# Two neighbouring steps change places in an attention and routing pipeline: ScalarE's copy of the first eight turned heads, and TensorE's turn of the second eight

**Profiler page.** One profiled execution on the slowest core, in us unless ns is written; L12 is line 12 of the kernel. 1 busy time (PEld: TensorE's weight loads), 2 busy tenths in 40 slices (PEclk: granted clock), 3 DMA queues, 4 the chain that ended last, 5 costly groups with the idle time before them and its releaser, 6 DMA issues.

```text
span 1566.9 us, 35047 instructions
## 1 busy us (share of the span) xinstructions
PE 1404.1 (90%) x9324; PEld 1147.9 (73%) x9324; DVE 1146.2 (73%) x3731; ACT 780.6 (50%) x2649; POOL 1001.1 (64%) x991
## 2 busy tenths in 40 slices
PE   3799999999999989999999997299999999999685
PEld 2578888888888778888888886277776777776453
DVE  2577878878788778788787875366777877655586
ACT  3456565565655645655646553044444444444453
POOL 3427777777777757777767665357777777777221
PEclk8799999999999999999999997599999999999798
DMA  8342332323323212122122129678777787785896
GB/s 284 110 131 73 103 115 84 116 87 101 114 84 111 92 54 81 67 73 78 54 78 70 61 74 281 201 216 245 235 224 233 238 239 242 236 241 153 339 420 250
DMA packets 182740, 246.40 MB, mean 157 GB/s; under 512 B 30732, under 2 KB 159321, under 8 KB 178148
## 3 DMA queue, kind: packets, MB, share of 16 engines
q1 hardware_dynamic: 149220, 169.97, 34.9%
q0 software_dynamic: 27648, 69.28, 12.0%
q10 hardware_dynamic: 5760, 5.87, 1.1%
HBM read 136.19 MB, written 117.19 MB: 162 GB/s over the span
## 4 chain that ended last, share of the span: by engine, by line
PE 55%; DVE 13%; issue 8%; POOL 8%; DMA 8%; ACT 6%; SPq 2%; POOLq 0%; DVEq 0%; ACTq 0%
PE bank_g L1660 8%; PE bank_c L620 7%; PE bank_d L756 7%; PE bank_y L1679 5%; PE bank_c L721 5%; PE bank_x L1642 5%; PE bank_d L745 4%; PE bank_e L620 3%; DMA results<-expert_out_scratch 3%; DMA expert_out_scratch<-y,target 3%; PE bank_c L701 2%; ACT q_work L852 2%; PE bank_a L620 2%; POOL expert_out_scratch L1601 2%; ACT stage_b L840 1%
## 5 line engine op out<-in xcount | busy, mean ns | idle before, releaser
L1601 POOL DMA_INDIRECT expert_out_scratch<-y,target x320 | 319.4, 998 | 126.5 <-issue 73.4
L565 POOL DMA_INDIRECT slot_scratch<-xrow x256 | 273.9, 1070 | 192.1 <-DVE xrow L1212 73.5
L852 ACT ACTIVATE q_work<-q_work 128x128 f32<-128x128 f32 x512 | 151.1, 299 | 129.3 <-DVE q_work L1050 129.2
L1660 PE MATMUL bank_g<-gu,x_turned 128*128 (+1 forms) x1408 | 195.4, 282 | 10.6 <-issue 6.3
L1719 ACT ACTIVATE x_turned<-bank_x 128x512 f32<-128x512 f32 x176 | 105.1, 597 | 189.7 <-PE bank_x L1642 178.0
L756 PE MATMUL bank_d<-wo_w,o2t 128*128 128x256 f32 x1536 | 193.4, 286 | 3.0 <-DVE o2t L969 3.0
L1660 PEld LDWEIGHTS bank_g<-gu,x_turned 128*128 128x128 f32 x1408 | 172.3, 193 | 25.5 <-issue 23.3
L756 PEld LDWEIGHTS bank_d<-wo_w,o2t 128*128 128x128 f32 x1536 | 187.6, 193 | 3.1 <-DVE o2t L969 3.1
L514 POOL TENSOR_TENSOR q_rs<-q_ve,minus_half 128x8 f32<-128x8 f32 x64 | 105.5, 1648 | 88.0 <-DVE q_ve L1040 87.6
L1827 DVE COPY y<-bank_y 128x512 f32<-128x512 f32 x160 | 110.6, 691 | 51.5 <-DMA expert_out_scratch<-y,target 40.1
L620 PE MATMUL bank_c<-wq_w,x1t 128*128 128x512 f32 x576 | 144.4, 396 | 3.6 <-DVE x1t L969 2.8
(11 more groups left out here) (253 smaller groups left out, 3186.9 us busy)
## 6 DMA issues: line engine op xcount, KB each, us to landing
x_rows<-slot_scratch SPq DMA_DIRECT2D x320, 136.0 KB
results<-expert_out_scratch SPq DMA_DIRECT2D x32, 1024.0 KB, 8.8
slot_scratch<-zeros SPq DMA_DIRECT2D x16, 816.0 KB, 4.5
dp<-in_down SPq DMA_DIRECT2D x161, 64.0 KB
slot_scratch<-zeros SPq DMA_DIRECT2D x8, 1088.0 KB, 8.4
gu<-in_gate_up SPq DMA_DIRECT2D x11, 768.0 KB, 9.9
expert_out_scratch<-y,target POOLq DMA_INDIRECT x320
token_row_scratch<-xrow SPq DMA_DIRECT2D x32, 136.0 KB, 1.8
```

Source lines behind the costliest of these rows:

```text
L565: nc.gpsimd.indirect_dma_start(out=slot_d[:, :], out_offset=bass.IndirectOffsetOnAxis(ap=xrow[slot][:, SLOT8 + k:SLOT8 + k + 1].bitcast(U3 ...
L852: last = nc.scalar.activation(q2s[:, h, :], q2[:, h, :], ACT.Square, accum_out=q2_ss[:, h:h + 1])
L1601: nc.gpsimd.indirect_dma_start(out=y_d[:, :], out_offset=bass.IndirectOffsetOnAxis(ap=target[n % 8][:, j:j + 1], axis=0), in_=y[s % 4][:, ...
L1660: mm = nc.tensor.matmul(bank_g[:, s % 2, j * P:(j + 1) * P], xt[s % 2][:, j, c, :], w, start=(c == 0), stop=(c == C - 1))
```

**Old kernel.**

| | before |
|---|---|
| median of three runs | 1583.57 us |
| profiled execution: its own time, its span | 1568.64 us, 1566.9 us |
| busy over the span: TensorE matmul | 1404.1 us (90%) |
| busy over the span: VectorE | 1146.2 us (73%) |
| busy over the span: GpSimd | 1001.1 us (64%) |
| busy over the span: ScalarE | 780.6 us (50%) |
| TensorE busy from 100 to 1000 us, at a granted clock of 0.98 | 850.32 us of 900 |

**Computes.**

```python
x = _layernorm(x + _L0_attn_ref(x, qkv, o_proj, gamma, beta))
# _L0_xattn_ref
q = (hidden_states @ Wq + bq).reshape(b, s, NH, HD).transpose(0, 2, 1, 3)
k = (encoder_hidden_states @ Wk + bk).reshape(b, se, NKV, HD).transpose(0, 2, 1, 3)
...
q = _rmsnorm(q, qn_w)
k = _rmsnorm(k, kn_w)
scores = jnp.einsum('bhsd,bhed->bhse', q, k) * scale
probs = jax.nn.softmax(scores + attention_mask[:, None, :, :], axis=-1)
out = jnp.einsum('bhse,bhed->bhsd', probs, v)
...
x = _layernorm(x + _L0_xattn_ref(x, ctx, mask, ...))
# _L0_ffn_ref
logits = x @ gate_w.T
topv, topi = jax.lax.top_k(logits, 8)
...
x = _layernorm(x + _L0_ffn_ref(x, ...))
```

**Modification.** On TensorE the second `query_transpose` of tile d moves ahead of `route_score` of tile f. On ScalarE the copy of the first half's turned heads moves ahead of the copy of the turned rows. In the program of ScalarE the next step begins right behind, so that tile c there is tile d for TensorE's next step, and tile e there is tile f.

```diff
@@ TensorE, step
                 at(d, query_transpose, 0)
                 at_slot(f, x2_transpose)
                 at(b, self_transpose)
+                at(d, query_transpose, 1)
                 at(f, route_score)
-                at(d, query_transpose, 1)
                 at(d, key_transpose)
                 at(b, self_score)
                 at(e, cross_attend, 1)
@@ ScalarE, step
                 at(c, square_keys)
                 at(d, cross_out_high, 0)
                 at(a, copy_uw)
+                at(c, copy_queries, 0)
                 at(e, copy_x2)
-                at(c, copy_queries, 0)
```

**After the run.** The edit hardly moved the run time (+0.35%).

The change makes the kernel a little slower. The median is 1582.83 us (34 runs, 1577.73 to 1590.32) against 1578.65 us (34 runs, 1568.49 to 1589.13) before; the ratio is 1.0035, with a 95% interval of 1.0023 to 1.0048, which on 1578.65 us is 5.5 us (3.6 to 7.6). The ratio is that of the means, 1583.65 and 1578.08 us; the medians lie 4.2 us apart. Forecast were 1594.5 us and a loss of 11 us: the right side, twice the size. The measured loss of 0.35% falls into the class "within 0.5%", which the forecast gave 0.27. The 1582.83 us lie inside the forecast's range (1582 to 1602), but by luck: the range was built on the 1583.57 us of three runs, and the same kernel has a median of 1578.65 us in 34.

What follows compares the result with a forecast made beforehand. The prediction took TensorE to bound the attention phase. 20 steps at 0.47 us and 10 at 0.15 gave a loss of 11 us, 0.7%, hence 1594.5 us, with a range of 1582 to 1602.

Steps and rivals of the forecast that it cites:

- TensorE sets the pace and has no gap later in the step: Attention phase: TensorE bounds it, and entering the rest of the step 0.45 to 0.5 us late is not absorbed.
- the two short waits become one longer one: TensorE before the second eight heads: idles some 0.73 us in one piece instead of 0.58 in two, losing 0.15.
- The step that failed: Turn of the keys: waits for VectorE's logits copy, starting near 519.6 instead of 519.16; 20 steps at 0.47 us.
- The discount for GpSimd: Turn of the keys: already waits for GpSimd in about a third of the steps; 10 steps at only 0.15 us.
- The way to the other side: Keys not stalled, earlier second copy starts masking and softmax 0.4 us sooner in 30 steps: about 1573 us; faster-class chance 0.06.

**Why the forecast had the right side and twice the size.**

**The main cause.** The change slows the kernel because the routing scores now stand right ahead of the turn of the keys on TensorE. Both use the same PSUM bank, and the keys may not be written before VectorE has copied the logits out. In the first half of the pipeline TensorE waits 0.41 us for that copy in every step (5.8 us in 14 waits), and the keys start 4.05 us after the first eight heads. Before, GpSimd's scaled keys held them until 3.76 or 3.83, in turn from step to step; they are ready at 3.72 with the change too, so the price is the 0.25 us, on average, by which the logits let them start later than GpSimd did. The step grows from 28.02 to 28.28 us. The proof is a square of four kernels: with 0.5 us of other TensorE work (the self scores) moved between scores and keys, the kernel with the change takes 27.82 us a step and the one without it 27.83. The changed kernel then ran at a ratio of 0.9972 to the kernel before, where the change alone ran at 1.0035.

**That TensorE sets the pace and has no gap later in the step: right.** The keys come 0.29 and 0.22 us later in the two kinds of step, and the step grows by 0.26. Nothing of it is absorbed or added.

**That the two short waits become one longer one, costing 0.15 us: the wait right, the cost wrong.** It is there, 0.68 us in place of 0.32 and 0.26. But it does not delay: from the first eight heads TensorE reaches the end of heads and scores 0.16 us sooner with the one wait than with the two (read at the self scores, in the two kernels where these come next: 3.47 against 3.63 us). A wait's length in the list is not its price. With ScalarE's half alone TensorE waits about 1.0 us for the turned rows in each step, 0.4 us more than the two old waits together, and the step stays at 28.02 us.

**The step that failed: the price of 0.47 us in 20 steps, for keys that start later behind the logits.** The mechanism was right and its size was not: the term measures 0.26 us. The forecast took 1.05 us from the start of the second eight heads to the start of the keys as TensorE's work. It was 0.93 us of work (so in the changed kernel, from these heads to the scores) and the other 0.12 a wait for GpSimd, which in the old kernel scaled the keys until 0.05 us before they were turned. The row that told it was in the same timeline, on the weight load: 0.20 us idle, released by GpSimd. The old kernel already paid some 0.18 us a step there; that is what it gained when only the self scores were moved ahead of the keys (27.83 against 28.02 us). The forecast carried the 0.12 us over into the new order, where TensorE does not wait for GpSimd at that place: it put the scores 1.06 us behind the second eight heads, where 0.93 was measured, and, mostly through that, the keys at 4.2 us after the first heads, where 4.05 was measured. This makes 0.15 of the 0.21 us between 0.47 and 0.26. The rest is the rounding up of its own difference of 0.44 us (519.6 less 519.16), and that it looked at one step only, one in which the old keys start at 3.76 and not at 3.83.

**The discount for GpSimd: right in kind, misplaced.** It was read from the listed waits, 8 in a stretch of 25 steps, and spread over a third of all steps at 0.15 us. GpSimd held the keys in the first half too, for some 0.2 us that only the list of the weight loads shows. In the second half, from 620 to 875 us, TensorE's matmuls wait 0.3 us or more for GpSimd in every second step, with the change (1.9 us in 4 waits of 9 steps) and without it (1.5 us in 5). The mean step grows there by 0.07 us only. With both corrections the sum is 14 times 0.26 plus about 11 times 0.07, 4.4 us, for the 11 forecast and the 5.5 (3.6 to 7.6) measured.

**The way to the other side**, that the earlier second copy speeds masking and softmax: it did not happen. The second copy did come sooner, 3.28 us after the first eight heads instead of 3.84, and yet the steps grew. With the self scores moved it comes 0.56 us sooner as well, and the steps are 27.82 against 27.83 us. That copy is not on the path. (0.4 us in 30 steps would have been 12 us, so 1571.6 and not 1573 us.)

The Trainium skill, in "Perfetto Trace Analysis", section "Per-instruction lifecycle", says that waiting for and the spreading of a semaphore lie outside an instruction's window in the profile. This trace agrees: the copy of the logits ends at 524.93 us and the keys start at 525.07, so 0.14 us of the 0.41 is in no row. The same page, under "Identifying the Most-Contended Engine", calls TensorE's share of time busy with matmuls no good measure of how close it is to its limit, and names the weight loads' share as a better one. The traces agree: moving the self scores in the old kernel took 0.18 us off each step, 0.65%; from 100 to 500 us the matmuls' busy time stayed (391.74 and 391.90 us, 98% in both), and that of the weight loads rose from 341.25 to 343.23 us, by 0.6%.

**Open.** The regular steps give 4.4 us of the 5.5 measured; where the rest lies, if it is not chance, is not shown. In the second half the change still costs 0.09 us a step when the self scores stand between (28.24 against 28.15), about 1 us in all. TensorE's turn of tile b, right behind that of the turned rows, waits there for ScalarE's copy `uw`, 1.7 us in 9 waits with the change and 0.9 in 5 without; no run shows whether that is the cause. Nor is it shown what one profiled pair owes to chance beyond the steps.

**What to carry to other kernels.**

Before two operations trade places in an in-order queue, ask what each one hid: the one that moves away may have covered the hand-over of a buffer between its neighbours, and the price is the wait that appears there less the wait that was there already. Take that second wait from both rows of the engine, the weight load's and the matmul's, because a start-to-start distance can contain a wait that the list of the matmuls leaves out. When a step repeats some thirty times, the period between two equal instructions measures a change of 0.1 us that single runs, 20 us apart from each other, cannot.

**What the runs showed of the hardware.**

The middle of the pipeline is a single long wait for VectorE (5.2 us before, 5.3 after), and what it costs afterwards differs from trace to trace. The granted clock in stretches of 5 us; columns are the stretch, its length, busy time and count of PE, PEld, DVE, ACT and POOL, the granted clock, DMA share and GB/s. First the kernel before, then the kernel after:

```profile
545.00:550.00 5.00, 1.91 (x14) 1.38 (x12) 4.35 (x16) 2.34 (x4) 2.48 (x3) 0.96 0.00 0
550.00:555.00 5.00, 2.62 (x12) 2.34 (x14) 3.54 (x17) 1.01 (x3) 2.38 (x4) 0.50 0.04 14
555.00:560.00 5.00, 5.00 (x43) 4.26 (x40) 2.94 (x12) 1.08 (x2) 0.98 (x2) 0.86 0.12 40
560.00:565.00 5.00, 5.00 (x45) 5.00 (x45) 4.83 (x10) 1.46 (x6) 4.03 (x5) 1.00 0.43 136
```

```profile
555.00:560.00 5.00, 1.58 (x8) 1.61 (x8) 3.99 (x17) 0.46 (x1) 1.43 (x3) 0.73 0.00 0
560.00:565.00 5.00, 5.00 (x25) 3.95 (x24) 2.29 (x11) 1.64 (x5) 1.25 (x2) 0.50 0.08 26
565.00:570.00 5.00, 5.00 (x26) 5.00 (x26) 3.17 (x11) 0.07 (x1) 3.33 (x3) 0.50 0.48 151
570.00:575.00 5.00, 5.00 (x40) 5.00 (x39) 4.83 (x8) 2.60 (x7) 2.50 (x3) 0.90 0.15 56
```

From the end of the wait on TensorE runs at the lower of its two clocks (0.50, 1.2 GHz). By the four rows added up, the low clock lasts some 7 us in the one trace and some 14 us in the other. It begins within the wait, which ends at 552.38 and at 558.42 us, so that an estimated 4 us of the one and 12 to 13 us of the other lie behind it, where TensorE has work. The two steps around it take 34.86 and 28.11 us in the one, 36.62 and 30.53 in the other, 4.2 us apart. It isn't the change alone that decides this: ScalarE's half alone took the short form (34.38 and 28.10), TensorE's half and both kernels with the moved self scores the long one (35.75 and 31.66, 35.75 and 30.60 for the last two), and one of these has nothing of the change. There is one trace of each kernel, so it is not shown what does decide it. The Trainium skill, in "TensorE: Matmul & The Clock Gate", section "Loop structure matters more than you think", has a long wait for a DMA between matmuls throw TensorE to half its clock. Here the wait is one for VectorE, and the rows agree: after some 5 us without a matmul the granted clock is down to 0.50, in the stretch in which the wait ends in the one trace and in the next one in the other.
